# Convolution taps by tap, finer steps for routing and scans, scatters by tile, and a new order of steps

**Profile.** One profiled execution on the slowest core, in us unless ns is written; L12 is line 12 of the kernel. 1 busy time (PEld: TensorE's weight loads), 2 busy tenths in 40 slices (PEclk: granted clock), 3 DMA queues, 4 the chain that ended last, 5 costly groups with the idle time before them and its releaser, 6 DMA issues.

```text
span 595.5 us, 11706 instructions
## 1 busy us (share of the span) xinstructions
PE 488.1 (82%) x3698; PEld 371.1 (62%) x3698; DVE 397.5 (67%) x1104; ACT 345.1 (58%) x835; POOL 328.5 (55%) x457
## 2 busy tenths in 40 slices
PE   4878999889979998898989989776578767786692
PEld 2555777577657866676666857555456655675572
DVE  3577797898868875869678878764575444353342
ACT  2463666775765765587647776635376553344463
POOL 2004651554766565486876684654176756635566
PEclk9789999999989999799999999887697787889888
DMA  8341346444464435346453726166636653465441
GB/s 244 104 107 37 109 122 137 82 115 101 127 141 101 148 61 161 78 122 154 88 152 81 176 83 140 60 151 198 152 85 167 145 147 101 144 171 152 126 127 58
DMA packets 64139, 73.76 MB, mean 124 GB/s; under 512 B 20077, under 2 KB 50990, under 8 KB 64080
## 3 DMA queue, kind: packets, MB, share of 16 engines
q1 hardware_dynamic: 53408, 46.65, 29.2%
q0 software_dynamic: 8848, 25.44, 16.8%
q10 hardware_dynamic: 1824, 0.93, 0.6%
HBM read 44.20 MB, written 19.22 MB: 107 GB/s over the span
## 4 chain that ended last, share of the span: by engine, by line
PE 49%; DVE 12%; DMA 9%; ACT 8%; issue 8%; SPq 7%; POOL 4%; another core or an unknown queue 2%; POOLq 0%; DVEq 0%; ACTq 0%
PE bank L1216 8%; PE bank L503 8%; PE bank L589 6%; DMA front<-in_hidden_t 5%; PE bank L521 3%; PE bank L947 3%; PE bank L1192 3%; DVE kq_in L543 3%; PE bank L957 2%; DMA hq<-hq 2%; ACT rows L940 2%; PE both L860 2%; PE bank L894 2%; SPq L634 1%
## 5 line engine op out<-in xcount | busy, mean ns | idle before, releaser
L1255 POOL DMA_INDIRECT out<-os,xs_token x71 | 70.3, 990 | 51.8 <-issue 16.7
L1216 PE MATMUL bank<-shared,front 128*128 x284 | 83.3, 445 | 17.1 <-ACT rs L1235 9.1
L543 DVE SCALAR_TENSOR_TENSOR kq_in<-shared,conv_w,kq_in 128x256 f32<-128x256 f32 x144 | 76.7, 543 | 23.0 <-ACT kq_in L539 19.5
L1002 POOL DMA_INDIRECT sorted_rows<-rows,index x64 | 67.4, 1054 | 29.2 <-issue 14.9
L1216 PEld LDWEIGHTS bank<-shared,front 128*128 128x128 f32 x284 | 60.8, 225 | 29.3 <-issue 20.3
L503 PE MATMUL bank<-front 128*64 128x256 f32 x512 | 65.7, 406 | 14.8 <-DMA front<-in_hidden_t 7.5
L589 PE MATMUL bank<-front 128*128 128x256 f32 x256 | 66.5, 411 | 2.6 <-ACT gate L559 1.4
L503 PEld LDWEIGHTS bank<-front 128*64 128x64 f32 x512 | 36.4, 145 | 35.5 <-DMA front<-in_hidden_t 9.2
L589 PEld LDWEIGHTS bank<-front 128*128 128x128 f32 x256 | 50.2, 204 | 12.9 <-issue 2.7
L1220 DVE BATCH_NORM_STATS2 st<-bank 128x6 f32<-128x256 f32 x71 | 27.1, 422 | 43.5 <-remote 15.3
L1249 ACT ACTIVATE os<-bank,rs 128x256 f32<-128x256 f32 x71 | 36.2, 560 | 17.4 <-DVE rs L1239 10.5
(11 more groups left out here) (212 smaller groups left out, 1254.4 us busy)
## 6 DMA issues: line engine op xcount, KB each, us to landing
front<-sorted_rows SPq DMA_DIRECT2D x71, 130.0 KB
front<-in_hidden_t SPq DMA_DIRECT2D x16, 512.0 KB
decay<-gate_clear SPq DMA_DIRECT2D x16, 512.0 KB
y<-in_hidden POOLq DMA_DIRECT2D x16, 512.0 KB
q<-kq_in SPq DMA_DIRECT2D x64, 64.0 KB, 3.1
carry<-carry_rows SPq DMA_DIRECT2D x32, 128.0 KB
hq<-hq SPq DMA_DIRECT2D x64, 64.0 KB
w<-state SPq DMA_DIRECT2D x32, 64.0 KB, 3.6
```

Of the source, the lines that this page charges most:

```text
L543: dve.scalar_tensor_tensor(dst, raw[g][:, kind, :, tap:tap + P], conv_w[:, kind, tap:tap + 1], dst, ALU.mult, ALU.add))
L1002: pool.indirect_dma_start(sorted_rows[:, :], bass.IndirectOffsetOnAxis(index[i2][:, b:b + 1], 0), R[:, b, :], None, bounds_check=NE * REGI ...
L1216: ins = pe.matmul(both[:, i, :], xs_t[t % TURNED][:, i, k, :], w_expert[:, k, bass.ds(expert, 1), :], start=k == 0, stop=k == KH - 1)
L1255: pool.indirect_dma_start(out[:, :], bass.IndirectOffsetOnAxis(xs_token[t % LOADS][:, i:i + 1], 0), os_[o][:, i, :], None, bounds_check=TO ...
```

**Old kernel.**

| what | before |
|---|---|
| time, median of 3 runs | 596.93 us (593.98 to 598.92) |
| the profiled execution: its own time, its span | 597.01 us, 595.5 us |
| mean granted TensorE clock | 0.915 |
| TensorE (PE) busy | 488.1 us (82%) |
| VectorE (DVE) busy | 397.5 us (67%) |
| ScalarE (ACT) busy | 345.1 us (58%) |
| GpSimd (POOL) busy | 328.5 us (55%) |

**Task.**

```python
k = causal_dwconv(hidden @ Wk.T, ckw, ckb)     # four taps; v and q likewise
alpha, eta, theta = ...                        # gates per token, from hidden
for c0 in range(0, S, 128):                    # chunks of 128 tokens, one after the other
    g = grad_fn(W_state, k[:, sl], v[:, sl]) * 0.1      # gradient of a two-layer memory, clipped to norm 1
    # S = eta S - theta g ;  W = (1 - alpha) W + S ;  one step per token
    (S_state, W_state), Wtraj = scan(step, (S_state, W_state), (g, eta, theta, alpha))
    out = W2t @ silu(W1t @ q)                  # with each token's own W1t, W2t
out = rms_normed(out @ Wo.T) * norm_g * (hidden @ gW.T + gb)
x = layernorm(hidden + out)
chosen = argmax(x @ gate_w.T)                  # one of 8 experts per token
x = layernorm(x + x @ expert_w[chosen].T)
```

**Patch.** The convolution's additions go tap by tap over the three kinds (key, value, query) in place of kind by kind, with a `yield` after each tap. The routing chain of the epilogue, the two short scans of `respond` and two operations of `learn` get a `yield` between them, with waits for the previous unit's readers. The row load drops its wait for the transposition. Each tile of a pair is scattered as soon as it is scaled. `ORDER` is a new string with 998 steps in place of 886.

```diff
         for kind in range(3):
-            dst = kq_in[i2][:, kind, :, :]
             wait("act", n("kv_raw"), n("q_raw"), *halo, *last)
             if kind == 2:
                 wait("act", o2("kq_ps"))
                 if n_of(c, g) >= 2:
                     act.wait_ge(s_q2[i2], arrived(c, g, 4) - 64)
             mark("act", n(f"conv{kind}0"),
-                 act.activation(dst, raw[g][:, kind, :, 0:P], ACT.Identity, bias=conv_b[:, kind:kind + 1], scale=conv_w[:, kind, 0:1]))
-            for tap in range(1, 4):
+                 act.activation(kq_in[i2][:, kind, :, :], raw[g][:, kind, :, 0:P], ACT.Identity, bias=conv_b[:, kind:kind + 1], scale=conv_w[:, kind, 0:1]))
+        for tap in range(1, 4):
+            for kind in range(3):
+                dst = kq_in[i2][:, kind, :, :]
                 wait("dve", n(f"conv{kind}{tap - 1}"))
                 mark("dve", n(f"conv{kind}{tap}" if tap < 3 else f"conv{kind}"),
                      dve.scalar_tensor_tensor(dst, raw[g][:, kind, :, tap:tap + P], conv_w[:, kind, tap:tap + 1],
                                               dst, ALU.mult, ALU.add))
             yield
...
+        wait("dve", o2("carry_t"))
         mark("dve", n("keep_t"), dve.tensor_tensor_scan(keep_t[i2][:, :], coef[i2][:, 0, :], zeros[:, :], 1.0, ALU.mult, ALU.add))
+        yield
         wait("dve", n("keep_t"))
         mark("dve", n("carry_t"), ...)
...
-        wait("dve", n("score_n"))
+        wait("dve", n("score_n"), o("is_best"))
         mark("dve", n("best"), dve.tensor_reduce(best[:, 0, :], score, AX.X, ALU.max))
-        wait("dve", n("best"))
+        yield
+        wait("dve", n("best"), o("ranked"))
         mark("dve", n("is_best"), ...)
         epi.freed_by(i, n("is_best"))
-        wait("dve", n("is_best"))
+        yield
+        wait("dve", n("is_best"), o("top"))
         mark("dve", n("ranked"), ...)
...
-        wait("sp", f"x_tr.{t - LOADS}", f"x_tok.{t - LOADS}")
+        wait("sp", f"x_tok.{t - LOADS}")
...
         for i in range(tiles_of(t)):
-            ins = act.activation(os_[o][:, i, :], both[:, i, :], ACT.Identity, bias=rs[o][:, 2, i:i + 1], scale=rs[o][:, 1, i:i + 1])
-        mark("act", f"x_os.{t}", ins)
+            mark("act", f"x_os{i}.{t}" if i < tiles_of(t) - 1 else f"x_os.{t}",
+                 act.activation(os_[o][:, i, :], both[:, i, :], ACT.Identity, bias=rs[o][:, 2, i:i + 1], scale=rs[o][:, 1, i:i + 1]))
         late.freed_by(key, f"x_os.{t}")
-        wait("pool", f"x_os.{t}", f"x_tok.{t}")
-        M.apart("pool")
         for i in range(tiles_of(t)):
+            wait("pool", f"x_os{i}.{t}" if i < tiles_of(t) - 1 else f"x_os.{t}", f"x_tok.{t}")
+            M.apart("pool")
             pool.indirect_dma_start(out[:, :], ...)
...
 ORDER = (
-    "p1p0p0p0p0p0p0p0p0p1p3p0p0p2p0l0p0p1s0p1s0p1p1p1p1p1l0l0p1s0p1l0p1l0l0l0l0s1s1l1p2p2p4s1p2l1s0p2s0p2l0l1p2p2p2r0l1l1s0l1"
+    "p0p1p0p2p0p0p0p0p0p1p0p0p0p0l0p4p0p1s0l0p1p1p1p1p1p5l0l0s0p1l0s0l0p1l0l0p1s1s0l0p1p3s1l1p2s1l0p2p2s0p2p2p2p2l1p2s0l1l1r0"
...
 )
```

More of the change, by code:

```diff
@@ L964, in epilogue @@
         score = bank[:, P:2 * P].rearrange("p (b r) -> p b r", b=NB)[:, :, 0:NE]
-        wait("dve", n("score_n"))
+        wait("dve", n("score_n"), o("is_best"))
         mark("dve", n("best"), dve.tensor_reduce(best[:, 0, :], score, AX.X, ALU.max))
-        wait("dve", n("best"))
+        yield
+        wait("dve", n("best"), o("ranked"))
         mark("dve", n("is_best"), dve.tensor_tensor(pick[:, 0], score, spread(best[:, 0, :].unsqueeze(2), 2, NE), ALU.is_ge))
         epi.freed_by(i, n("is_best"))
-        wait("dve", n("is_best"))
+        yield
+        wait("dve", n("is_best"), o("top"))
         mark("dve", n("ranked"), dve.tensor_tensor(pick[:, 1], pick[:, 0], spread(rank[:, :].unsqueeze(1), 1, NB), ALU.mult))
-        wait("dve", n("ranked"))
+        yield
+        wait("dve", n("ranked"), o("onehot"))
         mark("dve", n("top"), dve.tensor_reduce(best[:, 1, :], pick[:, 1], AX.X, ALU.max))
+        yield
         wait("dve", n("top"), o("pos_ps"), o("routed"))
@@ L991, in epilogue @@
         mark("pool", n("routed"), pool.tensor_tensor(routed[:, :, :], routed[:, :, :], onehot[:, :, :], ALU.add))
-        wait("dve", n("pos_ps"))
+        wait("dve", n("pos_ps"), o("where_f"))
         mark("dve", n("where"), dve.tensor_tensor(where[:, :, :], pos, onehot[:, :, :], ALU.mult))
         epi.freed_by(i, n("where"))
+        yield
         wait("dve", n("where"), o("index"))
@@ L1278 @@
 ORDER = (
-    "p1p0p0p0p0p0p0p0p0p1p3p0p0p2p0l0p0p1s0p1s0p1p1p1p1p1l0l0p1s0p1l0p1l0l0l0l0s1s1l1p2p2p4s1p2l1s0p2s0p2l0l1p2p2p2r0l1l1s0l1"
-    "s1l1p2r0p2r0s2p2l1l2s2l1s2s1p3p3l2p3p3s2l2p3r0p3p3s2r0l2r1e0l2s1p7l2p3s2p5p3e0l2p3r1s3p3l2r1e0l3s3l2p4p4p4p4e0p4p4l3p4r1"
-    "r1l3r2e0r0e1e1l3r2p4s4l3p4p4e0p5s4l3p4r2p5s3e1l3l3s4l4l3r2p5e1s3p6e0e0r1l4s3s3e0r3e1l4p5p5r3p5p5r2e2l4s4e1l4p5l4e2p5s4p5"
-    "e2s5r3s5l4s5p5e2l4l5p6s5e1p6e1l5l4p6s4e0r2r4e1p6r3p6s5l5p6p6r3l5e3par4l5e2p6l5p6p6s6s6l5e2r4e3l5e3l6s6l5p6p7e3p7p7l6e1r5"
@@ L1283 @@
[L1283 to L1290, removed]
@@ L1291 @@
-    "efx0x0x0x0x0x0x0x0x0x0x0x0x0x0x0eex0x0eex0efx0x0x0x0eex0efeex0rdsfx0x0efefx0efx0x0x0efz0x0x0x0x0z0x0x0x0x0x0x0x0x0x0x0x0"
-    "x0x0z0rez0z0x0z0x0x0x0x0rfz0x0z0x0x0x0x0x0x0x0x0x0x0x0x0x0x0x0x0x0x0x0x0x0x0x0x0x0x0x0x0x0x0x0x0x0x0x0x0x0x0x0x0x0x0x0x0"
-    "x0x0x0x0x0x0x0x0x0x0x0x0x0x0x0x0x0x0x0x0x0x0x0x0x0x0x0x0rfx0x0x0x0x0x0x0x0x0x0x0x0x0x0x0x0re"
+    "p0p1p0p2p0p0p0p0p0p1p0p0p0p0l0p4p0p1s0l0p1p1p1p1p1p5l0l0s0p1l0s0l0p1l0l0p1s1s0l0p1p3s1l1p2s1l0p2p2s0p2p2p2p2l1p2s0l1l1r0"
+    "p2p2l1s1s0p2r0s2l1r0l1l1l1s1s2l2p3l1s2p3p3l2p3p3p3r0l2s1l2p3s2s2e0r0s2l2s1r1e0l2l2l2p3l2p3r1p3s3s3e0l3p3r1s3s2s3p4p4p4p4"
@@ new lines @@
+    "r1p4l2e0p4p4l3p4e1l3l3r2p4l3e0s3p4r0e1l3r1s4p4r2l3l3s4r2e0s4e1l3l4p5p7p5s4p5l3p5p5r2p5p5p5l4s3e0p5l4p5e0s4r1l4e0e0e1r3r2"
+    "l4s3p6s4s4p5e2p8e1e2e0r3l4e0e1p6p6l4e0e2p6r3p6e1l4p6l4p6l5l4s5p6r3p6e2e1l5e0e0e1r4e1l5l5s5p6p6e1e2l5e3e3s5l5r3r2s6r4s5e1"
+    "s6l5e2l5p6r4s6l5p7e1e3l6p7l5p7s5s6e1e3l6l6p7s5p9r4l6e1p7p7p7s5e2p7r5l6p7p7e3e4r3r5l6r4p7l6s7e4e3l6pbs7l6r5p8e4p8s7s6l7e2"
+    "p8e2e2l6e2p8p8s6r5e4e2l7p8p8e3p8l7e2s6e3pcp8l7e2pae2s7p8e3e3r6e4p8r6l7r5l7e3s8e5e3s8r6s7e4p9p9l7e3e5r4e5p9l7e4l7s8p9l7l8"
@@ new lines @@
+    "p9p9s7e5p9e3s7e3p9p9p9l8r6e4r7e4l8l8r6e4p9s9l8e5r7s9e6s8s8l8e5pas9r7l8e4pas9s8e6e6s8e4par5s9e4pal8r7pal8pae6pae5l9l8e4r7"
+    "l9s9e5e4l9r6l9e5e5r8sae6e5l9r8e7r8l9l9pasapapae7l9e5sae5pbl9sae6pae7lapbl9pbr7e7e5lae5pblae6lapbs9pbpbr8e7r9lae8lasae8la"
+    "r8lae7pblasbr9e8pbpbr9lbe6pcpbe6pee6sblbpce6sbe6lasae6pdpce8sbe6e6lblbpcpcpce7r9pce8lbrae9lbpclbe9r8sae8sblbr9e9pclbe7ra"
+    "pcrasce7e7e7pdscsce8e7r9e9lce7pclbe8pdlcsbsbe8e8e7pdpfe8e7scralce9pdrbpdeaealcpdpde8rbpdlclce9rblcpdeapde8ralce9ealcscsc"
@@ new lines @@
+    "sdsdlde9rbe8pdlde9lde9lcscpee8lde9ebe9ldeaebsde9sdrcpeldpeldsdpeeapeebpeldperbraldrcpeebearclde9e9lesdearceaseeaeapeeape"
+    "leeblerdseleseecebeasepfleecpepfececsdleeaeardlelepfpfebpfpfrbpfrcebecsesepfebw0ebrdebpfpfebleeblelfecrdebebsfy0sfy0y0ed"
+    "sfedsfy0lfy0repflfedy0lfsfrex0rdrelfedecw0w0rex0eex0edlflfx0eey0lfx0edx0eex0x0eex0lfeclfx0x0x0x0ecx0x0x0ececx0edsfx0ecx0"
+    "ecx0x0rfecedecedx0edx0edx0edeex0ededx0x0rfx0x0x0rfeex0eerfefx0edx0x0efx0efefx0x0x0x0x0x0x0x0x0x0x0eex0x0eex0x0eex0x0x0ef"
@@ L1294 @@
+    "x0x0x0eex0x0eex0efeex0x0x0eex0x0efx0efx0x0efeex0efefefefx0efx0x0x0x0x0x0x0serdx0x0efx0x0x0x0sfz0x0z0x0x0x0z0z0z0x0x0x0x0"
+    "x0z0rfz0rex0z0x0x0x0x0x0x0x0x0x0x0x0x0x0x0x0x0x0x0rfrex0x0x0x0x0x0x0x0x0x0x0x0x0x0x0x0rcx0x0x0x0x0x0x0x0x0x0x0x0x0x0x0x0"
+    "x0x0x0x0x0x0x0x0x0x0x0x0x0x0x0x0x0x0x0x0x0x0x0x0x0x0x0x0x0x0x0x0x0x0x0x0x0x0"
 )
```

**After the run.** Faster: a run takes 3.1% less time than it did.

The change makes the kernel faster: 580.06 us (median of 10 executions, 573.79 to 588.6) against 596.59 us of the kernel before (10 executions, 592.24 to 600.93). The ratio is 0.9688, with a 95% interval from 0.9637 to 0.9739, or about 18.6 us; the medians differ by 16.5 us. Some executions of either kernel are slow, mostly at a lower granted clock: the medians here are of all executions, the ratios with an interval of the others alone (six of the ten after, at clocks of 0.912 to 0.936), and the profiled execution of the kernel after, 587.84 us at a clock of 0.909, is a slow one, some 8 us over the median.

What follows compares the result with a forecast made beforehand. TensorE's own work was taken to bound the main part, waits and the clock the tail. Convolution 5, routing chain 2 and scatters 2 sum to 9 us: 597 - 9 = 588 us, between 574 and 601.

Steps and rivals of the forecast that it cites:

- convolution 5: Convolution by tap: VectorE idles 19.5 us for ScalarE's first multiplications; a quarter to a third counted as won, 5 us.
- finer steps 2: Routing chain as single steps: longer work slips between its 186 ns operations, but TensorE hardly waits for them; 2 us.
- scatters 2: Tail: each pair's first scatter can leave one 560 ns ScalarE scaling sooner; at most 20 us, counted as 2 us.
- how much of it is kept: Whole kernel: the new order decides how much of the 9 us sum is kept; no size of its own.
- TensorE's own work bounds the main part: Main part, 50 to 395 us: nearly all TensorE's own work, left unchanged; at most about 8%, some 29 us, winnable.
- the shorter wait of the row load: Row load: its shorter wait counts as nothing.
- The way to the other side: Keys and values finish up to 3.3 us later, sixteen times; a sixth of 52 us reaching TensorE gives 606 us.

**Why the prediction was right in direction and half the size.**

The main cause of the measured outcome is the new order of the large steps, in the main part above all, together with the convolution tap by tap; neither does it alone. With the changed code in the old order the kernel took 599.83 us (ratio 1.0117 to the kernel before), with the new order and the old convolution and scatters 593.33 us (0.9903), with the new order and the taps alone 581.26 us (0.972 of the medians), and with the whole change 580.06 us (0.9688). With the same code, the new order up to the load of the expert weights (some 390 us into the span) and the old one behind it gave 0.9856, the reverse 1.0046: the main part's order is needed, and the end's adds to it. What this buys is mostly idle time of TensorE: in the main part (from 50 us until the last unit's keys and values are transposed) 34.2 us before the change and 26.2 after it, and in the handover, from there to the first pair of expert tiles, which took 25.9 us before and 21.0 after. In the profiled executions these 12.9 us are more than the whole difference of the spans, 8.9 us: TensorE was busy 2.3 us longer in the main part, at a clock of 0.95 against 0.97, and the rest of the span, the end part, was 1.7 us longer.

The step that failed is how the sum was put together. The prediction added the code's parts to 9 us (convolution 5, finer steps 2, scatters 2) and let the new order decide "how much of it is kept", so the order could only take away and had no price of its own. The runs show the opposite: without the new order the parts gain nothing and cost about 1% (1.0117), and on the same code the order is worth 4.3 points, from 1.0117 to 0.9688, some 26 us.

Point by point:

- That TensorE's own work bounds the main part, and that some 29 us of its idle time at most could be won there: right in kind. The idle time was 34.2 us, and 8 to 10 us of it went (26.2 us after the change, 24.8 us with order and taps alone). That the change leaves TensorE's own work as it is did not hold to the microsecond: its busy time in the main part was 316.44 us before, 318.74 after and 309.10 with order and taps alone.
- The convolution, 5 us: this term was too small behind the new order, and too large in the old one, where all parts together gained nothing. Put on top of the new order, with scatters and the shorter wait, the taps took the ratio from 0.9903 to 0.9688, about 12.8 us; the intervals of the two ratios leave this size open by some 7 us either way. The prediction counted a part of VectorE's 19.5 us of waiting for ScalarE's multiplications. It named that neighbours on VectorE no longer depend on each other, but gave it no price: successive additions start 396 ns apart by tap and 520 ns by kind, and VectorE's busy time for them fell from 76.7 to 67.9 us. The wait itself fell too, from 19.5 to 10.6 us, but in the old order it was still 18.7 us with the same code.
- The order had no term and was the largest one. No row of the kernel before had its price, since a row shows what one order makes of the waits, not what another would.
- The finer steps, 2 us for the routing chain's: nothing. With the short operations of routing, scans and learning back to back again and all large steps in place the kernel took 579.17 us (0.968). One split does count, that of the keys' and values' transposition from the short scans: tied together again they gave 0.9792. With the parts of all split steps together, and so with larger work of routing and learning moved as well, it was 0.9883. What counted, by elimination, is where the large work that shares a step with the short operations may stand.
- The scatters by tile, 2 us, and the shorter wait of the row load, nothing: neither is seen. With both put back the kernel took 581.26 us, and its end part was 167.2 us long, against 170.7 us with the whole change and 169.0 us before it. In the trace of the kernel after no instruction waits for one of these scatters.
- The way to the other side, keys and values ready up to six operations or 3.3 us later in each unit, 606 us: this price did not show, and the count was wrong. By tap the transposition needs the eighth of the nine additions, by kind the sixth. At the distances measured, that is 7 x 396 ns and one operation of 480 ns, or 3.25 us, against 2.96 us, so some 0.3 us later where nothing comes between. In the old order the change did cost 1.2%, but in that kernel's profile the main part was 6.3 us shorter than before the change (344.3 against 350.6), while the handover and the end part were 2.6 and 2.9 us longer. What the 1.2% is made of stays open.

Also open: why the two halves need each other. The idle time before the convolution's additions is 20 to 23 us with none or one of them and 10.6 to 13.7 us with both, and it goes back to 17.8 us when the transposition is tied to the scans again; it tells them apart but gives no reason, and that the new order was laid out for the shorter convolution is an inference. How much of the gain the end's order carries is also known only roughly, as is why TensorE's busy time differs by some 9 us between profiled executions of kernels with the same matmuls.

**What to carry to other kernels.**

When a change brings a new order of steps with it, give the order a term of its own and a wide one: here the code in the old order was 1.2% slower and the order with the old code about 1% faster (its interval reaches nothing), yet together they gained 3.1%, so the parts could not be added. Price a chain of dependent operations by the distance of their starts, which can be read off a timeline (group length less the last operation, over the number of steps), and not by the length of one. Splitting off short operations was of use here only where it freed a large one that shared their step.

**What the runs showed of the hardware.**

VectorE starts the next operation sooner when it doesn't need the one before. The timeline of the kernel before shows one unit's nine additions (start us, us, count):

```profile
53.31 2.96 DVE L543 SCALAR_TENSOR_TENSOR kq_in<-shared,conv_w,kq_in 128x256 f32<-128x256 f32 x6 [0.27 <-ACT kq_in L539]
...
57.32 1.52 DVE L543 SCALAR_TENSOR_TENSOR kq_in<-shared,conv_w,kq_in 128x256 f32<-128x256 f32 x3
```

and that of the kernel after:

```profile
51.06 3.78 DVE L544 SCALAR_TENSOR_TENSOR kq_in<-shared,conv_w,kq_in 128x256 f32<-128x256 f32 x9
```

Three in a chain take 1.52 us; less the last one's 0.48 us that is 520 ns from start to start. Six take 2.96 us, which is four dependent steps of 520 ns, one independent step of 0.40 us and the last one's 0.48. Nine by tap take 3.78 us, 396 ns from start to start and 0.61 us for the last. Over all additions that start within 700 ns of the one before, the median distance is 520 and 517 ns in the two kernels by kind (before the change, and the new order alone) and 396 ns by tap (after the change, and the changed code in the old order), whichever the order, although one operation lasts 476 to 485 ns (median) in all four. So independent operations of this shape overlap by some 80 ns, and a dependent one starts some 35 ns after the end of the one before.

The Trainium skill, page "VectorE: DVE Perf Modes", section "The DRAIN you can't avoid", says that the next operation does not start until the pipeline is empty, and that a semaphore after each of eight copies cost nothing extra. The runs here show a case that does cost: waiting for the operation just before took 124 ns more from start to start than waiting for one three places back. The same section says that a next operation that is not held starts earlier. That agrees with the 80 ns of overlap here. By the measurement, the same nine additions are worth about 0.7 us less per unit in the form without chains (six steps of 124 ns).
